# Vision block on one core: the feed-forward weights are prepared inside attention instead of in a stage of their own

## The diff under test

The stage `quantise_weights` is gone. Its loads are issued near the start of attention; VectorE quantises the weights after its last row maxima; TensorE turns them, and makes the row of down scales, in seven portions between units 1 to 7 of the last step, in the three PSUM banks that the row maxima used; VectorE copies them out, where ScalarE did so before. The weights, their scales and the clip factors stay in buffers that outlive the stage. The token scale is made at the end of `project_out`, and the sigmoid of the clip factors at its start.

```diff
+    A = S["inputs"]
+    kept = S["kept"] = ExitStack()
+    def keep(name, shape, dt=F32):
+        return kept.enter_context(nc.sbuf_tensor(name, shape, dt))
+    NR = 2 * FT + KT
+    wgt, wut = keep("wgt", [P, KT, FF], BF16), keep("wut", [P, KT, FF], BF16)
+    wdt = keep("wdt", [P, FT, D], BF16)
+    wscale = keep("wscale", [P, NR])
+    drow = keep("drow", [P, D])
+    clip = keep("clip", [P, 2])
+    S["weights"] = wgt, wut, wdt, wscale, drow, clip
...
+        wg, wu, wd = sb("wg", [P, FT, D]), sb("wu", [P, FT, D]), sb("wd", [P, KT, FF])
+        qg, qu, qd = sb("qg", [P, FT, D], BF16), sb("qu", [P, FT, D], BF16), sb("qd", [P, KT, FF], BF16)
+        wmax, winv = sb("wmax", [P, NR]), sb("winv", [P, NR])
+        one_rows = sb("one_rows", [P, P])
+        diag = sb("diag", [P, KT, P])
...
+        def turn_bank(i):
+            return ps_a[:, i % NA].bitcast(BF16)
...
             max_rows(0, 0)
+            for n, (t, name) in enumerate(((wg, "w_gate"), (wu, "w_up"))):
+                sp.dma_start(t[:, 0:FULL, :], A[name][0:FULL * P].rearrange("(t p) d -> p t d", p=P))\
+                    .then_inc(w_in[n], 16)
+                sp.dma_start(t[0:REST, FULL, :], A[name][FULL * P:FF]).then_inc(w_in[n], 16)
+            sp.dma_start(wd[:], A["w_down"].rearrange("(t p) d -> p t d", p=P)).then_inc(w_in[2], 16)
+            for n, name in enumerate(("clip_x", "clip_down")):
+                sp.dma_start(clip[:, n:n + 1], A[name].rearrange("(a n) -> a n", a=1).to_broadcast([P, 1]))\
+                    .then_inc(clip_in, 16)
...
+            then(nc.vector.memset(wg[REST:P, FULL, :], 1.0))
+            then(nc.vector.memset(wu[REST:P, FULL, :], 1.0))
+            for i, (w, q, r, tiles) in enumerate(((wg, qg, 0, FT), (wu, qu, FT, FT), (wd, qd, 2 * FT, KT))):
+                rows = slice(r, r + tiles)
+                dve.wait_ge(w_in[i], 16 * w_loads[i])
+                then(nc.vector.tensor_reduce(wmax[:, rows], w[:], AX_X, ALU.max, apply_absolute_value=True))
+                then(nc.vector.tensor_scalar(wscale[:, rows], wmax[:, rows], 1.0 / QMAX, None, ALU.mult))
+                then(nc.vector.reciprocal(winv[:, rows], wscale[:, rows]))
+                for t in range(tiles):
+                    last = nc.vector.tensor_scalar(w[:, t, :], w[:, t, :], winv[:, r + t:r + t + 1], QMAX,
+                                                   ALU.mult, ALU.min)
+                then(last)
+                then(nc.vector.tensor_scalar(w[:], w[:], -QMAX - 1.0, MAGIC, ALU.max, ALU.add))
+                nc.vector.tensor_scalar(q[:], w[:], -MAGIC, None, ALU.add).then_inc(q_ready, 1)
+            for t in range(KT):
+                nc.vector.tensor_scalar(diag[:, t, :], ident[:], wscale[:, 2 * FT + t:2 * FT + t + 1], None,
+                                        ALU.mult).then_inc(diag_s, 1)
+            for i, dst in enumerate((wgt, wut)):
+                for k in range(KT):
+                    dve.wait_ge(turned, KT * i + k + 1)
+                    nc.vector.tensor_copy(dst[:, k, :], turn_bank(KT * i + k)[:, 0:FF]).then_inc(w_out, 1)
+            dve.wait_ge(turned, 2 * KT + 1)
+            nc.vector.tensor_copy(wdt[:, 0:4, :], turn_bank(2 * KT).rearrange("p (t d) -> p t d", d=D))\
+                .then_inc(w_out, 1)
+            dve.wait_ge(turned, 2 * KT + 2)
+            nc.vector.tensor_copy(wdt[:, 4, :], turn_bank(2 * KT + 1)[:, 0:D])
+            nc.vector.tensor_copy(wdt[0:REST, 5, :], turn_bank(2 * KT + 1)[0:REST, D:2 * D])
+            dve.wait_ge(turned, 2 * KT + 3)
+            nc.vector.tensor_copy(drow[:], ps_a[:, (2 * KT + 2) % NA, 0:D])
...
+            def turn_weights(i):
+                if i < NA:
+                    pe.wait_ge(a_read, len(A_TILES) * STEPS)
+                else:
+                    pe.wait_ge(w_out, i - NA + 1)
+                if i < 2 * KT:
+                    pe.wait_ge(q_ready, i // KT + 1)
+                    k = i % KT
+                    for t in range(FT):
+                        m = ftile(t)
+                        last = nc.tensor.transpose(turn_bank(i)[:, t * P:t * P + m],
+                                                   (qg, qu)[i // KT][0:m, t, k * P:k * P + P], ident[0:m, 0:m])
+                elif i < 2 * KT + 2:
+                    pe.wait_ge(q_ready, 3)
+                    for t in range(4) if i == 2 * KT else range(4, FT):
+                        m = ftile(t)
+                        for k in range(KT):
+                            at = (t % 4) * D + k * P
+                            last = nc.tensor.transpose(turn_bank(i)[0:m, at:at + P], qd[:, k, t * P:t * P + m],
+                                                       ident[:])
+                else:
+                    pe.wait_ge(diag_s, KT)
+                    for k in range(KT):
+                        last = nc.tensor.matmul(ps_a[:, i % NA, k * P:k * P + P], one_rows[:], diag[:, k, :],
+                                                start=True, stop=True)
+                last.then_inc(turned, 1)
             def body(b, last):
                 for s in range(G * UNITS):
                     k = s // UNITS
+                    if last and k == 3 and 1 <= s % UNITS <= 2 * KT + 3:
+                        turn_weights(s % UNITS - 1)
...
-        project_out(nc, A, S, yt, amax)
-        quantise_weights(nc, A, amax, wgt, wut, wdt, scale, drow)
+        project_out(nc, A, S, yt, amax, wscale, clip, scale)
...
+            nc.gpsimd.memset(scale["magic"], MAGIC)
+            pool.wait_ge(am_s, 1)
+            nc.gpsimd.partition_all_reduce(gm[:], am[:], P, bass.bass_isa.ReduceOp.max).then_inc(gm_s, 1)
...
+            nc.scalar.activation(scale["sig"], clip[:], ACT.Sigmoid).then_inc(sig_s, 1)
             rounds(act, body)
...
             rounds(dve, body)
+            dve.wait_ge(y_max, NCH)
+            nc.vector.tensor_reduce(am[:], amax[:], AX_X, ALU.max).then_inc(am_s, 1)
+            dve.wait_ge(gm_s, 1)
+            dve.wait_ge(sig_s, 1)
+            nc.vector.tensor_scalar(sx[:], gm[:], scale["sig"][:, 0:1], 1.0 / QMAX, ALU.mult, ALU.mult)\
+                .then_inc(sx_s, 1)
+            dve.wait_ge(sx_s, 1)
+            nc.vector.reciprocal(scale["inv_x"], sx[:])
+            nc.vector.tensor_scalar(scale["gate"], wscale[:, 0:FT], sx[:, 0:1], None, ALU.mult)
+            nc.vector.tensor_scalar(scale["up"], wscale[:, FT:2 * FT], sx[:, 0:1], None, ALU.mult)
...
-def quantise_weights(nc, A, amax, wgt, wut, wdt, scale, drow):
```

More of the change, by code:

```diff
@@ L56, in phase_tokens @@
 def phase_tokens(nc, A, S):
+    S["inputs"] = A
     with ExitStack() as ctx:
@@ L514, in phase_attention @@
         mrow = sb("mrow", [PARTS * HG, 2 * CH], BF16)
+        FULL = FF // P
+        REST = FF - FULL * P
+        wg, wu, wd = sb("wg", [P, FT, D]), sb("wu", [P, FT, D]), sb("wd", [P, KT, FF])
[3 more added lines that the diff above has]
+        diag = sb("diag", [P, KT, P])
         ps_s = pb("ps_s", [P, 2, 2, CH])
@@ L535, in phase_attention @@
         o_st = [sem(f"o_st{c}") for c in range(2)]
+        w_in = [sem(f"w_in{n}") for n in range(3)]
+        w_loads = (2, 2, 1)
+        clip_in = sem("clip_in")
+        rows_one = sem("rows_one")
+        step = sem("step")
+        q_ready = sem("q_ready")
+        diag_s = sem("diag_s")
+        turned = sem("turned")
+        w_out = sem("w_out")
         block = ctx.enter_context(nc.Block())
@@ L608, in _ @@
                 sp.wait_ge(o_st[c], 16 * (STEPS + 1))
+            sp.wait_ge(clip_in, 32)
         @block.gpsimd
@@ L658, in body @@
                         mask_probs(n, k, u, last and k == 3)
+            nc.gpsimd.memset(one_rows[:], 1.0).then_inc(rows_one, 1)
             cut_max(0, 0)
@@ L756, in _, with then @@
                 maxima(4 * (BATCH - 1) + k + 2, k, True)
+            steps = [0]
+            def then(ins):
+                steps[0] += 1
+                ins.then_inc(step, 1)
+                dve.wait_ge(step, steps[0])
+            then(nc.vector.memset(wg[REST:P, FULL, :], 1.0))
[27 more added lines that the diff above has]
+            nc.vector.tensor_copy(drow[:], ps_a[:, (2 * KT + 2) % NA, 0:D])
         @block.tensor
@@ L854, in _ @@
             pe.wait_ge(ones_in, NB)
+            pe.wait_ge(rows_one, 1)
             turn(0, 0, 0)
@@ L870, in phase_ffn @@
         zmax = ctx.enter_context(nc.sbuf_tensor("zmax", [P, NCH, FT], F32))
-        wgt = ctx.enter_context(nc.sbuf_tensor("wgt", [P, KT, FF], BF16))
-        wut = ctx.enter_context(nc.sbuf_tensor("wut", [P, KT, FF], BF16))
-        wdt = ctx.enter_context(nc.sbuf_tensor("wdt", [P, FT, D], BF16))
+        wgt, wut, wdt, wscale, drow, clip = S["weights"]
         col = ctx.enter_context(nc.sbuf_tensor("col", [P, 3 * FT + 8], F32))
-        drow = ctx.enter_context(nc.sbuf_tensor("drow", [P, D], F32))
         scale = {
@@ L887, in phase_ffn, with project_out @@
         ffn_final(nc, S, out, xq, wgt, wut, wdt, scale, drow)
-def project_out(nc, A, S, yt, amax):
+    S["kept"].close()
```

(36 more changed lines are left out.)

## The computation

```python
def _act_fake_quant(x, clip_factor):
    scale = sigmoid(clip_factor) * max(abs(x)) / 127          # one scale for all tokens
    return clip(round(x / scale), -128, 127) * scale
def _weight_fake_quant(w):
    scale = max(abs(w), axis=1, keepdims=True) / 127          # one scale for each row
    return clip(round(w / scale), -128, 127) * scale

h = layernorm(gelu(unshuffle(x) @ w1 + b1) @ w2 + b2) * gamma + beta
h = h + causal_attention(_layernorm(h))                        # 16 heads, output_proj
t = _act_fake_quant(_layernorm(h), clip_x)                     # 16384 x 256
gate = t @ _weight_fake_quant(w_gate).T                        # w_gate, w_up: 704 x 256
up = t @ _weight_fake_quant(w_up).T
z = _act_fake_quant(silu(gate) * up, clip_down)
return h + z @ _weight_fake_quant(w_down).T                    # w_down: 256 x 704
```

## Baseline

| | us |
|---|---|
| time, median of 3 runs | 3837.3 (3831.2 to 3837.36) |
| the profiled execution's own time | 3832.3 |
| its span in the trace | 3830.6 |
| TensorE busy | 3513.5 (92%) |
| VectorE busy | 3245.9 (85%) |
| ScalarE busy | 2072.4 (54%) |
| GpSimd busy | 1347.8 (35%) |
| mean granted TensorE clock | 0.973 of full |

### Profiler output for the unedited kernel

How to read it: one execution, slowest core, us unless ns; L and a number is a source line. 1 busy time by engine, 2 the same in 40 slices (tenths; PEclk the granted TensorE clock), 3 DMA queues, 4 the chain that set the end, 5 groups by cost and what they waited for, 6 DMA issues and landing times. The chain is left out here.

```text
span 3830.6 us, 84505 instructions
## 1 busy us (share of the span) xinstructions
PE 3513.5 (92%) x23033; PEld 1956.9 (51%) x23080; DVE 3245.9 (85%) x8282; ACT 2072.4 (54%) x2702; POOL 1347.8 (35%) x1754
## 2 busy tenths in 40 slices
PE   8999999999958999999999999999999897687998
PEld 7888888888842333333333333333332686232444
DVE  7888888888858888988888989888895598898998
ACT  2332222333213676676766767666676322686876
POOL 3444444444431222222122222222212244464777
PEclk9999999999977999999999999999999999898999
DMA  2222222222253454554544545455451686000333
GB/s 90 100 95 82 93 95 100 100 100 84 86 123 58 76 93 83 88 88 80 96 76 88 89 80 96 76 89 88 82 94 39 227 286 222 0 0 11 110 110 121
DMA packets 202636, 363.14 MB, mean 95 GB/s; under 512 B 22913, under 2 KB 123009, under 8 KB 202241
## 3 DMA queue, kind: packets, MB, share of 16 engines
q1 hardware_dynamic: 202496, 361.79, 40.3%
HBM read 208.08 MB, written 152.04 MB: 94 GB/s over the span
## 5 line engine op out<-in xcount | busy, mean ns | idle before, releaser
L683 ACT ACTIVATE p_prob<-p_ps_s 128x1024 f32<-128x1024 f32 (+2 forms) x1280 | 1145.4, 936 | 542.9 <-PE p_ps_s L789 542.0
L741 DVE CUSTOM_DVE_ANT_0 p_ps_a<-p_ps_a,p_mask 128x128 f32<-128x128 f32 (+3 forms) x2048 | 976.0, 512 | 180.7 <-PE p_ps_a L766 167.8
L766 PE MATMUL p_ps_a<-p_k,p_q 96*128 96x512 bf16 (+3 forms) x3072 | 888.4, 336 | 74.2 <-DVE p_mx L741 44.6
L649 POOL TENSOR_SCALAR_AFFINE_SELECT p_prob<-p_prob 128x512 f32<-128x512 f32 x512 | 326.1, 637 | 1399.2 <-ACT p_prob L683 1399.2
L766 PEld LDWEIGHTS p_ps_a<-p_k,p_q 96*128 96x128 bf16 x3072 | 292.0, 97 | 867.4 <-DVE p_mx L741 598.9
L789 PE MATMUL p_ps_s<-p_q,p_k 99*128 99x512 bf16 (+3 forms) x3072 | 709.1, 328 | 18.2 <-ACT p_mrow L672 6.5
L745 DVE TENSOR_REDUCE p_mx<-p_ps_a 128x1 f32<-128x512 f32 x1024 | 696.5, 687 | 29.7 <-PE p_ps_a L766 24.8
L805 PE MATMUL p_ps_o<-p_prob,p_v 128*17 128x512 f32 (+3 forms) x6144 | 652.1, 493 | 3.7 <-ACT p_osb L692 2.5
L789 PEld LDWEIGHTS p_ps_s<-p_q,p_k 99*128 99x128 bf16 x3072 | 275.2, 98 | 154.7 <-ACT p_mrow L672 21.8
L1351 PE MATMUL p_ps_gu<-yt,wgt 128*128 (+2 forms) x751 | 231.1, 388 | 68.2 <-DVE p_z L1460 32.0
L741 DVE DVE_READ_ACCUMULATOR2_ANT p_mx<- 128x1 f32 x2048 | 289.5, 141 | 2.4 <-issue 2.4
(11 more groups left out here) (175 smaller groups left out, 6018.8 us busy)
## 6 DMA issues: line engine op xcount, KB each, us to landing
scratch_qk<-p_qkp SPq DMA_DIRECT2D x128, 384.0 KB, 2.6
p_q<-scratch_qk SPq DMA_DIRECT2D x384, 128.0 KB, 4.3
p_k<-scratch_qk SPq DMA_DIRECT2D x384, 128.0 KB, 7.1
scratch_h<-p_h SPq DMA_DIRECT2D x64, 512.0 KB, 3.3
scratch_o<-p_osb SPq DMA_DIRECT2D x128, 256.0 KB, 4.7
p_o<-scratch_o SPq DMA_DIRECT2D x32, 1024.0 KB, 7.1
p_h<-scratch_h SPq DMA_DIRECT2D x64, 512.0 KB, 4.4
scratch_v<-p_vsb SPq DMA_DIRECT2D x32, 544.0 KB, 3.6
```

What stands on the lines that cost most here:

```text
L649: nc.gpsimd.affine_select(out=part, in_=part, compare_op=ALU.is_ge, fill=0.0, base=0, pattern=[[0, HG], [1, P]], channel_multiplier=-1).th ...
L683: nc.scalar.activation(prob[u % NP][:, heads[0]:heads[-1] + 1, c0:] .rearrange("p (a b) n -> p a b n", a=2), ps_s[:, pair_bank(k, at), :, ...
L741: nc.vector.tensor_tensor_reduce(src, src, mask[:, CH - w:], 1.0, NEG, ALU.add, ALU.max, dst).then_inc(a_read, 1)
L766: nc.tensor.matmul(ps_a[:, t % NA, 0:w], qst[k][0:SR, qb // 4, hh, P * (qb % 4):P * (qb % 4) + P], kst[k][0:SR, kc, hh, 0:w], start=True, ...
```

## A guess before measuring

The weight stage, running alone, put 27.5 us on the path; with 10.2 us staying, the gap shrinks about 17 us. Less 3 us charged for TensorE in attention, 14 us gained: 3823 us, range 3812 to 3831.

## On the chip

Run time stayed within half a per cent, down by 0.40%.

| | before | after |
|---|---|---|
| time, median of 6 runs each, us | 3830.34 (3827.74 to 3837.36) | 3816.91 (3811.17 to 3822.18) |
| ratio | | 0.9960, 95% interval 0.9946 to 0.9975 |
| span of the profiled execution, us | 3830.6 | 3810.5 |
| TensorE / VectorE / ScalarE / GpSimd busy, us | 3513.5 / 3245.9 / 2072.4 / 1347.8 | 3519.2 / 3247.0 / 2066.8 / 1345.2 |

The account below looks back on a forecast made before the run.

Parts of the forecast that it names:

- some 17 us forecast: Stretch between projection stage and first feed-forward pass: 27.5 us, of which 10.2 us stay, so it shrinks about 17 us.
- Term one, the all-reduce: Token scale after the last maximum: the all-reduce's 7.8 us start-up moves with it, no longer hidden; 10.2 us stay.
- 0.3 + 7.8 + 1.1 + 1.0: Token scale's remaining path: small reduction, all-reduce start-up, all-reduce itself, small vector instructions with block's exit; 10.2 us.
- Term two, TensorE's added work: Last attention step: TensorE has no room; 36 transposes and four small matmuls make about 3.5 us, 3 charged.
- VectorE's part: End of attention: VectorE free for the last 57.85 us before projection, so some 17 us quantising and seven copies fit.
- The loads at the start of attention: Start of attention: weight loads issued there are hidden, charged nothing.
- The case for a slower kernel: Last attention step: TensorE at half clock costs 16 us more, transposes 6; 3842 us; chance of slower 0.03.

## Looking back

### Why the prediction was right, and which terms were off

**The main cause.** The weight stage stood alone on the path: nothing of the feed-forward pass could begin, and nothing of the projection was left. From the start of the last maximum over the tokens to the first feed-forward instruction the kernel took 28.67 us before and 7.11 us after. With the weights moved into attention and the scale left in a stage of its own that stretch was 10.44 us, so 18.2 of the 21.6 us gained come from taking the weights off the path. The scale's move adds 3.3 us on top, and alone it lengthens the stretch: with the weight stage kept, it grew to 32.18 us, and the whole time, 1.0006 of before (0.9997 to 1.0016), did not show it.

**The direction and the size.** The prediction forecast a gain of 14 us; the medians moved by 13.4, the ratio is 0.996 (0.9946 to 0.9975). The time of 3823 us was 6 above the measured 3816.91: it was counted down from a median of three runs, 3837.3, which over six runs is 3830.34. The two traces put the gain at 19.3 us, so the sum was too small by 5 us in them; two terms were mis-sized and a third was missing. That the forecast of 14 us lies so near the 13.4 between the medians is in part luck, with runs that spread over 10 us. The direction is not: the part of the path that was to shrink did, by 21.56 us against some 17 forecast.

**Term one, the all-reduce: 10.2 us forecast from the end of the last maximum, 5.9 measured.** The prediction took the 7.8 us of idle time in front of the all-reduce as a cost that begins with its input. It begins when GpSimd reaches the instruction. Counted from there the wait was 5.86 us after the change, 5.74 with the scale moved alone and 5.8 with the scale in its own stage; counted from the ready input it was 4.3 us after the change and 5.6 in the stage of its own. At the end of the projection GpSimd gets there 1.55 us before the input is ready, so that much is hidden. The rest of the old 7.8 us probably has to do with the weight loads: with the same 2.16 MB of loads put back beside it, the wait rose from 5.86 to 7.01 us in the one run made, and the last 0.8 us stays open. The all-reduce itself is listed at 1.08 us before and 0.38 after. The forecast's 0.3 + 7.8 + 1.1 + 1.0 was in the trace 0.2 + 4.3 + 0.4 + 1.0. The Trainium skill, page "GPSIMD Engine Reference", section "2.1 Instruction dispatch", says that the first call to a freshly loaded kernel pays for loading its code, some 6 us (5.95 measured), and that no instruction in the profile shows it. The traces without loads beside the all-reduce agree in size, at 5.6 to 5.9 us, and add that the waiting for data runs beside it: the wait was the same whether the input was ready 0.2 or 1.55 us after GpSimd got there.

**Term two, TensorE's added work: 3 us forecast, 1.00 measured.** The work was sized well (3.5 us forecast; 4.19 us by the portions' own records, 3.08 us by TensorE's busy time in the step). What was wrong is the charge of nearly all of it to the path, read from a single wait of 0.20 us: a queue with many short waits can take work in. In the last attention step before the change TensorE was idle for 2.45 of the 19.29 us: it was busy 15.25 of the first 16.40 us, and behind the last exponentials it still waited 1.25 us for GpSimd's masks. After it, TensorE was busy 18.32 of 18.36 us up to the same point, and idle for 0.37 of the step's 20.29 us. So 2.1 of the 3.08 us went into idle time, and 1.00 was paid. The room is now used up: with every transpose done twice, another 3.08 us of busy time made the step 3.04 us longer.

**The missing term: +1.3 us in the projection stage**, 254.79 us before and 256.09 after from the last copy of attention to the last maximum. Two chunks take 14.76 us where they took 14.67. In the four other kernels with the weights moved the same stretch was 255.7 to 256.7 us, and with the weights left where they were 254.7, so it goes with the change; why was not found.

**VectorE's part held.** It was called free for 57.85 us before the projection stage. The row ends inside that stage, so some 48 us of it lie in attention; the quantising took 19 of them and was done 9.80 us before the first turned tile was ready. The loads at the start of attention delayed nothing that the trace shows: from the same vector instruction near the end of the token stage to the last attention step it was 1957.9 us before and 1956.2 after. The other five kernels lie between 1958.9 and 1962.3 there, so a delay of a few us would not show.

**The case for a slower kernel did not come.** It wanted TensorE at half clock in the last attention step. The granted clock there was full in both traces (1.00), and the transposes took 0.10 us each (0.59 us for six). The 0.14 of the weight stage, which the prediction used for its slow case, was measured at a granted clock of 0.50, to which the clock had fallen by the end of the projection stage, where TensorE stood idle for 6.12 us before its last matmuls, and at which it stayed through the weight stage.

### What to carry to other kernels

A stage that only prepares constants costs its whole chain, whatever the engines' shares say. Look for an engine that runs dry before a stage ends (here VectorE, for the last 48 us of attention) and put the preparation there, in small portions between units of the engine that is nearly full. Work that such a stage hid comes into the open when the stage goes: look in the trace for the moment from which its wait runs, here the one at which its engine reaches it. And read a gain of a few microseconds at landmarks of the trace, since the whole time spread over 10 us here.

### What the runs showed of the hardware

- A GpSimd all-reduce is paid twice: 5.6 to 5.9 us before it can start (7.0 and 7.8 with loads beside it), and again at the first `tensor_tensor` on GpSimd behind it, which began 7.0 to 7.8 us after its input was ready in all six kernels that have the all-reduce, the one before the change included. Replaced by a plain copy, both went, 10.7 us together, for an instruction listed at 0.38 us. Not every GpSimd instruction pays the second wait: with the scale moved alone, a `memset` began 0.71 us after the all-reduce ended and two mask instructions followed at once, and the `tensor_tensor` 34 us later still paid it. The second wait did not run beside the wait for data, though GpSimd had been idle for 10 to 34 us. The code has that wait for data in an instruction of its own ahead of the subtraction; whether this is why was not tried.
- VectorE scaled the six tiles of the first weight in 2.45 us and those of the second in 1.67 (1.67 for both in the old weight stage); the first ran while GpSimd had small work, the second while it was idle:

```profile
2944.99 2.45 DVE L816 TENSOR_SCALAR p_wg<-p_wg,p_winv 128x256 f32<-128x256 f32 x6
...
2945.49 0.25 POOL L681 TENSOR_TENSOR p_mpart<-p_mrest,p_mpart 128x32 bf16<-128x32 f32 x1
2945.70 1.32 POOL L689 TENSOR_SCALAR_AFFINE_SELECT p_prob<-p_prob 128x512 f32<-128x512 f32 x2
...
2952.02 1.67 DVE L816 TENSOR_SCALAR p_wu<-p_wu,p_winv 128x256 f32<-128x256 f32 x6
```

  The Trainium skill, page "GPSIMD Engine Reference", section "1. Specifications", lists GpSimd's way to the on-chip memory as shared with VectorE, with contention for VectorE instructions in a mode of two ports or with two inputs from that memory; the two rows fit that, and no run here isolates it.
